# Attention core: row maxima ahead of the low part, and six score products in one step

## The chip, the cores and the metric

One core of a Trainium2 chip runs the whole program. The metric is device time in microseconds; the median of a few runs counts.

## The reference

Four layers run one after another on 1250 node rows of 768 features: a relational graph convolution, a top-1 mixture of experts, a graph attention layer, and self-attention with mixed low-rank experts. The change touches only the core of the last layer:

```python
qkv = qkv.reshape(b, s, 3, H, head_dim).transpose(2, 0, 3, 1, 4)
q, k, v = (qkv[0], qkv[1], qkv[2])
attn = jax.nn.softmax(jnp.einsum('bhqd,bhkd->bhqk', q, k) * scale, axis=-1)
out = jnp.einsum('bhqk,bhkd->bhqd', attn, v)
```

with 12 heads of 64 features and 1250 rows, which the kernel pads to 10 blocks of 128.

## The kernel before

`attention_phase` works head by head. For each head and each block of 128 queries (a tile `j`, 120 in all) TensorE forms the scores against all 1250 keys in three PSUM banks, two products each (high and low part of the keys), six in all (`scores`, lines 2354 and 2356). VectorE takes the negated maximum of each row (`largest`, line 2474, 128x1250). After the tenth tile of a head two small operations make the shift of all its queries (lines 2481 and 2484), TensorE turns it (`turn_shift`, line 2363), VectorE copies it (`take_shift`, line 2492), and SP copies it into two rows of `q_shift` (line 2329).

The second half of the work goes in steps `n`, 30 to a head: three chunks of query blocks (4, 3 and 3 blocks), each against 10 blocks of keys. In a step TensorE computes the turned scores, keys by queries, with the shift in the same product (`turn`, lines 2375 and 2376); ScalarE takes the exponential (line 2443), and one step behind it the high 16-bit part (`first_part`, line 2435); VectorE takes the low part (`second_part`, line 2498); four steps later TensorE multiplies both parts with the values (`products`, lines 2393, 2395 and 2397). After ten steps VectorE divides and stores a chunk (`evict`, lines 2506, 2509 and 2511).

Scores of the next head run beside the steps of this one: tile `j` belongs to the three steps with `j == NT + (n + AHEAD) // 3`, AHEAD = 10. `part` is `(n + AHEAD) % 3`. Tile 13 falls at steps 0 and 1, tile 119 at 318 and 319. The scores of all tiles of the steps use the same three banks, so a tile's scores wait until the maximum of the tile before is taken (semaphore `most_s`). Each engine executes its instructions in the order in which the loops write them:

```python
for n in range(-AHEAD, HEADS * STEPS + LAG):      # TensorE; LAG = 4
    turn(n); products(n - LAG)
    scores(j, (0, 1) if part == 1 else (2,))      # part 1 or 2
    turn_shift(...)                               # part 1, once a head
for n in ...:                                     # VectorE
    second_part(n - 1)
    take_shift(...)                               # part 1, once a head
    largest(j)                                    # part 2
    evict(...)                                    # n % 10 == 5
```

ScalarE does exponential `n`, then `first_part(n - 1)`. Rings hold the rest apart: three PSUM banks of turned scores, five buffers of exponentials, seven of high and low parts.

Of the kernel before, what the change touches and what calls it, by code (L numbers as in the profile page):

```python
# [13 lines left out]
NT = -(-N // P)  # L14
# [2030 lines left out]
HEADS, HC = 12, 64  # L2045
# [210 lines left out]
def attention_phase(nc, qk_dram, v_rows, v_most, ident, out):  # L2256

    with Phase(nc, "attn") as ph:
        TURNS = [(0, 4), (4, 3), (7, 3)]
        ERING = 5  # L2260
        NC, STEPS = len(TURNS), len(TURNS) * NT
# [37 lines left out]
        def sums_at(h, c):  # L2299


            return (h * NC + c) % 2, 0 if TURNS[c][1] == 4 else 4 * LOW

        def score_banks(j):


            return 3 * (j % 2) if j < NT else 0

        def keys_of(s):
            return P if s < NT - 1 else LAST  # L2310

        with nc.Block() as block:
# [30 lines left out]
            @block.tensor  # L2343
            def _(pe):
                def scores(j, keys):
                    h, t = divmod(j, NT)
                    k, at, bank = h % SETS, slice(t * P, (t + 1) * P), score_banks(j)
                    if t == 0:
                        pe.wait_ge(qk_in[k], (h // SETS + 1) * LOADS * 16)
                    if keys[0] == 0 and j >= (2 if j < NT else 1):  # L2350
                        pe.wait_ge(most_s, j - (j < NT))
                    for b in keys:
                        k0, w = KEYS_AT[b]
                        pe.matmul(banks[:, bank + b, 0:w], q_both[k][:, at], k_twice[k][:, k0:k0 + w],  # L2354
                                  start=True, stop=False)
                        last = pe.matmul(banks[:, bank + b, 0:w], q_both[k][:, at], k_low[k][:, k0:k0 + w],
                                         start=False, stop=True)
                    if keys[-1] == 2:
                        last.then_inc(scored, 1)

                def turn_shift(h):
                    pe.wait_ge(shift_s, 2 * h + 2)
                    pe.transpose(shift_at, shift[:, h % 2, :, :].rearrange("p k t -> p (k t)").bitcast(F32), ident[:, :])\
                        .then_inc(shift_turned, 1)

                def turn(n):
                    h, i = divmod(n, STEPS)
                    c, s = divmod(i, NT)
                    k, (t0, nt), m = h % SETS, TURNS[c], keys_of(s)
                    if i == 0:  # L2370
                        pe.wait_ge(shift_in[k], (h // SETS + 1) * 32)
                    if n >= 3:
                        pe.wait_ge(exp_s, n - 2)
                    to, at = slice(s * P, s * P + m), slice(t0 * P, (t0 + nt) * P)
                    pe.matmul(turned[n % 3][0:m, 0:nt * P], k_twice[k][:, to], q_both[k][:, at], start=True, stop=False)
                    pe.matmul(turned[n % 3][0:m, 0:nt * P], k_ones[k][:, to], q_shift[k][:, at], start=False, stop=True)\  # L2376
                        .then_inc(turned_s, 1)

                def products(n):
                    h, i = divmod(n, STEPS)  # L2380
                    c, s = divmod(i, NT)
                    t0, m = TURNS[c][0], keys_of(s)
                    if n == 0:
                        pe.wait_ge(v_hi_s, NT)
                        pe.wait_ge(v_lo_s, NT)
                        pe.wait_ge(v_step, 4)
                    pe.wait_ge(lo_s, n + 1)
                    bank, first = sums_at(h, c)
                    if s == 0 and h * NC + c >= 2:
                        pe.wait_ge(evicted, h * NC + c - 1)  # L2390
                    for u in range(TURNS[c][1]):
                        at, to = slice(u * P, (u + 1) * P), first + u * LOW
                        pe.matmul(acc[bank][:, to:to + LOW], p_hi[n % RING][0:m, at], values[0:m, s, h, 0:LOW],
                                  start=s == 0 and u == 0, stop=False, skip_group_check=True)
                        pe.matmul(acc[bank][:, to:to + HC], p_hi[n % RING][0:m, at], values[0:m, s, h, LOW:VW],
                                  start=False, stop=False, skip_group_check=True)
                        last = pe.matmul(acc[bank][:, to:to + LOW], p_lo[n % RING][0:m, at], values[0:m, s, h, 0:LOW],
                                         start=False, stop=True, skip_group_check=True)
                    last.then_inc(used, 1)

                pe.wait_ge(v_step, 1)
                pe.transpose(turned[0][0:1, 0:P], v_top[:, :], ident[:, :]).then_inc(v_turned, 1)
                pe.wait_ge(v_step, 2)
                pe.matmul(turned[1][:, 0:1], ones[:, :], v_peak[:, :], start=True, stop=True).then_inc(v_turned, 1)
                pe.wait_ge(v_step, 3)
                pe.wait_ge(ones_s, 2 * SETS)
                for j in range(NT):
                    scores(j, (0, 1, 2))
                for n in range(-AHEAD, HEADS * STEPS + LAG):
                    if 0 <= n < HEADS * STEPS:  # L2410
                        turn(n)
                    if n >= LAG:
                        products(n - LAG)
                    j, part = NT + (n + AHEAD) // 3, (n + AHEAD) % 3
                    if j < HEADS * NT and part:
                        if j % NT == 0 and part == 2:
                            pe.wait_ge(rows_s, j // NT)
                        scores(j, (0, 1) if part == 1 else (2,))
                    if part == 1 and j % NT == 0 and j <= HEADS * NT:
                        turn_shift(j // NT - 1)  # L2420

# [28 lines left out]
            def _(v):  # L2450
# [19 lines left out]
                def largest(j):  # L2470
                    h, t = divmod(j, NT)
                    v.wait_ge(scored, j + 1)
                    bank = score_banks(j)
                    v.tensor_reduce(least[:, h % 2, t:t + 1],  # L2474
                                    banks[:, bank:bank + 3, :].rearrange("p b c -> p (b c)")[:, 0:N], AXX, ALU.max,
                                    negate=True).then_inc(most_s, 1)
                    if t == NT - 1:
                        v.wait_ge(most_s, j + 1)
                        if h >= 2:
                            v.wait_ge(shift_turned, h - 1)  # L2480
                        v.tensor_scalar(shift[:, h % 2, 0, :], least[:, h % 2, :], SHIFT_TOP, None, ALU.add)\
                            .then_inc(shift_s, 1)
                        v.wait_ge(shift_s, 2 * h + 1)
                        v.scalar_tensor_tensor(out=shift[:, h % 2, 1, :], in0=least[:, h % 2, :], scalar=SHIFT_TOP,
                                               in1=shift[:, h % 2, 0, :].bitcast(F32), op0=ALU.add, op1=ALU.subtract)\
                            .then_inc(shift_s, 1)

                def take_shift(h):
                    v.wait_ge(shift_turned, h + 1)
                    if h >= 2:  # L2490
                        v.wait_ge(shift_in[(h - 2) % SETS], ((h - 2) // SETS + 1) * 32)
                    v.tensor_copy(shift_rows[:, h % 2, :], shift_at).then_inc(rows_s, 1)

                def second_part(n):
                    nt = TURNS[n % STEPS // NT][1]
                    m = keys_of(n % NT)
                    v.wait_ge(hi_s, n + 1)
                    v.tensor_tensor(p_lo[n % RING][0:m, 0:nt * P], e[n % ERING][0:m, 0:nt * P],  # L2498
                                    p_hi[n % RING][0:m, 0:nt * P], ALU.subtract).then_inc(lo_s, 1)
# [16 lines left out]
                    largest(j)  # L2516
                    value_low(j)
                for n in range(-AHEAD, HEADS * STEPS + LAG + 2):
                    if 1 <= n <= HEADS * STEPS:
                        second_part(n - 1)  # L2520
                    j, part = NT + (n + AHEAD) // 3, (n + AHEAD) % 3
                    if part == 1 and j % NT == 0 and j <= HEADS * NT:
                        take_shift(j // NT - 1)
                    if part == 2 and j < HEADS * NT:
                        largest(j)
                    if n >= NT + LAG + 1 and n % NT == LAG + 1:
                        g = n // NT - 1
                        evict(g // NC, g % NC)
# [125 lines left out]
```

## Time and profile before

| what | us |
|---|---|
| median of 3 runs | 5164.28 (5163.85 to 5169.02) |
| the profiled execution's own time | 5161.71 |
| its span, first to last instruction | 5160.1 |
| attention core, first maximum to last | 4491.5 to 5025.9 |
| TensorE busy, whole span | 4235.1 (82%) |
| VectorE busy, whole span | 2468.9 (48%) |
| ScalarE busy, whole span | 1286.7 (25%) |

The span is what the trace covers; the own time adds what lies around it. Shares of the whole span are averages over very different stages, so the stage around the change has to be read by itself. Matmuls overlap: one's duration is longer than the distance to the start of the next.

### The profile page before, as it was taken

Reading aid. Unit: us, or ns where it says so; the run is one execution under the profiler, and the core shown is the slowest. Engines: PE = TensorE matmul, PEld = TensorE weight load, DVE = VectorE, ACT = ScalarE, POOL = GpSimd, SP = SyncE. Lnnn points to the kernel's source line nnn. Section 1 sums busy time; section 2 is a strip of 40 time slices with the busy share of each in tenths; the row PEclk is TensorE's granted clock in tenths of the full one; section 3 lists DMA queues with packets and bytes.
Section 4 is the critical chain, followed back from the end, with each engine's and each line's share of the span. In section 5 each row is a group of like instructions: output and inputs, shape, how many; then the busy total and the mean of one; then the engine's idle time right before and its main releaser. Section 6 shows DMA issues by size and latency. Waiting matters only on the chain. (4 is left out here: it accounts for less than half of the span.)

```text
span 5160.1 us, 80043 instructions
## 1 busy us (share of the span) xinstructions
PE 4235.1 (82%) x30415; PEld 3121.7 (60%) x30415; DVE 2468.9 (48%) x4576; ACT 1286.7 (25%) x2773; POOL 394.9 (8%) x604
## 2 busy tenths in 40 slices
PE   4775399999998599999997997877388469777778
PEld 4775255555554355555555886867288357655567
DVE  7764533333333533333334445479623733466764
ACT  2333211111110111111111221278213211155563
POOL 4663000000000000000000000000200300000000
PEclk9887699999999799999998998989699769899999
DMA  1345311111110211111111004244231214312212
GB/s 39 89 91 135 110 52 49 50 51 52 53 52 12 82 53 52 51 51 51 52 51 44 28 19 143 75 122 128 103 111 46 90 59 141 86 42 63 46 38 83
DMA packets 339374, 354.06 MB, mean 69 GB/s; under 512 B 165718, under 2 KB 287768, under 8 KB 338883
## 3 DMA queue, kind: packets, MB, share of 16 engines
q1 hardware_dynamic: 206478, 262.20, 17.5%
q0 software_dynamic: 10528, 52.71, 3.1%
q10 hardware_dynamic: 122004, 34.01, 3.0%
q8 instruction: 265, 4.34, 0.4%
q14 instruction: 99, 0.80, 0.1%
HBM read 271.30 MB, written 77.41 MB: 68 GB/s over the span
## 5 line engine op out<-in xcount | busy, mean ns | idle before, releaser
L819 PE MATMUL rgcn_sums<-rgcn_counts,x_part 128*128 128x512 f16 (+1 forms) x5760 | 1022.3, 339 | 5.3 <-issue 5.3
L819 PEld LDWEIGHTS rgcn_sums<-rgcn_counts,x_part 128*128 128x128 f16 x5760 | 560.9, 98 | 458.5 <-issue 7.6
L791 PE MATMUL rgcn_prod<-rgcn_w_hi,rgcn_m_hi 128*128 128x384 f16 x2160 | 706.4, 327 | 23.1 <-issue 13.6
L791 PE MATMUL rgcn_prod<-rgcn_w_lo,rgcn_m_hi 128*128 128x384 f16 x2160 | 706.2, 327 | 0.0
L791 PE MATMUL rgcn_prod<-rgcn_w_hi,rgcn_m_lo 128*128 128x384 f16 x2160 | 706.1, 327 | 0.0
L849 ACT ACTIVATE rgcn_m_hi<-rgcn_mean 128x512 f16<-128x512 f32 (+1 forms) x324 | 172.7, 551 | 1771.0 <-DVE rgcn_mean L883 1631.9
L894 DVE SCALAR_TENSOR_TENSOR rows<-rgcn_prod,rgcn_unscale,rows 128x384 f32<-128x384 f32 x360 | 221.8, 616 | 576.0 <-PE rgcn_prod L791 576.0
L883 DVE TENSOR_TENSOR rgcn_mean<-rgcn_sums,rgcn_inv 128x512 f32<-128x512 f32 (+1 forms) x288 | 161.0, 587 | 671.3 <-PE rgcn_sums L819 661.4
L204 PE MATMUL adj_acc<-adj_hot_column,adj_hot_source 128*128 128x144 f16 x4000 | 305.3, 237 | 100.7 <-ACT adj_count L360 77.6
L204 PEld LDWEIGHTS adj_acc<-adj_hot_column,adj_hot_source 128*128 128x128 f16 x4000 | 287.0, 103 | 104.8 <-issue 93.0
L791 PEld LDWEIGHTS rgcn_prod<-rgcn_w_hi,rgcn_m_hi 128*128 128x128 f16 x2160 | 211.9, 98 | 165.9 <-issue 15.6
L791 PEld LDWEIGHTS rgcn_prod<-rgcn_w_lo,rgcn_m_hi 128*128 128x128 f16 x2160 | 211.9, 98 | 140.9 <-issue 1.7
L791 PEld LDWEIGHTS rgcn_prod<-rgcn_w_hi,rgcn_m_lo 128*128 128x128 f16 x2160 | 211.9, 98 | 140.9 <-issue 1.7
L2498 DVE TENSOR_TENSOR attn_p_lo<-attn_e,attn_p_hi 128x384 f16<-128x384 f32 (+1 forms) x360 | 206.9, 598 | 157.6 <-ACT attn_p_hi L2435 157.2
L2354 PE MATMUL attn_banks<-attn_k_twice,attn_q_both 128*128 128x512 f32 x360 | 151.8, 422 | 127.8 <-DVE attn_least L2474 114.3
L289 POOL TENSOR_SCALAR adj_hot_column<-adj_ids,adj_rec 128x16 f16<-128x16 f32 x400 | 244.3, 656 | 135.8 <-PE adj_acc L206 121.1
L2443 ACT ACTIVATE attn_e<-attn_banks 128x384 f32<-128x384 f32 (+1 forms) x360 | 194.2, 539 | 240.7 <-PE attn_banks L2376 236.5
L316 DVE TENSOR_SCALAR adj_hot_source<-adj_source_ids,adj_rec 128x1280 f16<-128x1280 f16 x400 | 228.0, 570 | 0.0
L1857 PE MATMUL agg_acc<-gat_xl,agg_p_hi 128*128 128x258 f32 x800 | 171.3, 313 | 59.6 <-DVE agg_p_lo L1798 56.9
L869 DVE TENSOR_TENSOR rgcn_m_lo<-rgcn_mean,rgcn_m_hi 128x512 f16<-128x512 f32 (+1 forms) x324 | 191.0, 589 | 38.6 <-ACT rgcn_m_hi L849 24.9
L2435 ACT ACTIVATE attn_p_hi<-attn_e 128x384 f16<-128x384 f32 (+1 forms) x360 | 204.5, 569 | 0.0
L357 ACT ACTIVATE adj_stage<-adj_acc 128x384 f16<-128x384 f32 x320 | 138.2, 456 | 253.6 <-PE adj_acc L206 127.5
(380 smaller groups left out, 7756.6 us busy)
## 6 DMA issues: line engine op xcount, KB each, us to landing
rgcn_counts<-edge_counts SPq DMA_DIRECT2D x320, 128.0 KB, 2.1
rgcn_w_raw<-L_gnn_W POOLq DMA_DIRECT2D x16, 2304.0 KB, 9.5
edge_counts<-adj_stage ACTq DMA_DIRECT2D x80, 320.0 KB
agg_counts<-all_counts SPq DMA_DIRECT2D x80, 256.0 KB, 2.6
res_none<-no_edge SPq DMA_DIRECT2D x20, 640.0 KB, 4.5
agg_counts<-all_counts SPq DMA_DIRECT2D x90, 128.0 KB, 2.0
experts_raw<-L_ffn_W SPq DMA_DIRECT2D x8, 1152.0 KB, 5.8
rgcn_counts<-edge_counts SPq DMA_DIRECT2D x160, 56.5 KB, 1.8
```

The source lines that it names most:

```text
L204: pe.matmul(acc[:, m // 3, (m % 3) * COLS:(m % 3 + 1) * COLS], source[:, m * P:(m + 1) * P], column, start=first and m % 3 == 0, stop=True ...
L289: pool.tensor_scalar(hot_column[:, (j * EC + c) % NHOT, KEYS:COLS], ids[:, k, KEYS:COLS], rec[:, j % NREC, c, 2:3], None, ALU.is_equal)\
L316: v.tensor_scalar(hot_source[:, (j * EC + c) % NHOT, :], source_ids[:, :], rec[:, j % NREC, c, 0:1], None, ALU.is_equal)\
L791: last = pe.matmul(prod[h][:, 0:HD], a[k][:, f, at], b[w_k][:, f, half(h)], start=f == 0 and b is w_hi and a is m_hi, stop=f == KB - 1 and ...
L819: last = pe.matmul(sums[f][:, 0:width(c)], part[:, s, f * P:(f + 1) * P], counts[:, s % CS, 0:width(c)], start=s == 0 and part is x_hi, st ...
L849: act.activation(m_hi[k][:, f, 0:width(c)], mean[:, f % 2, 0:width(c)], ACT.Copy)\
L869: v.tensor_tensor(m_lo[k][:, f, 0:width(c)], mean[:, f % 2, 0:width(c)], m_hi[k][:, f, 0:width(c)], ALU.subtract).then_inc(m_lo_made, 1)
L894: v.scalar_tensor_tensor(out=out[:, t, half(h)], in0=prod[h][:, 0:HD], scalar=unscale[w_k][:, 0:1], in1=out[:, t, half(h)], op0=ALU.mult, ...
L1857: last = pe.matmul(acc[g % 2 * 4 + k * B + b][:, 0:w], pa[n % 4][:, k * P:(k + 1) * P], x[xb][:, s, at:at + w], start=s == 0 and pa is p_h ...
L2435: act.activation(p_hi[n % RING][0:m, 0:nt * P], e[n % ERING][0:m, 0:nt * P], ACT.Copy).then_inc(hi_s, 1)
L2443: act.activation(e[n % ERING][0:m, 0:nt * P], turned[n % 3][0:m, 0:nt * P], ACT.Exp, scale=HC ** -0.5).then_inc(exp_s, 1)
L2498: v.tensor_tensor(p_lo[n % RING][0:m, 0:nt * P], e[n % ERING][0:m, 0:nt * P], p_hi[n % RING][0:m, 0:nt * P], ALU.subtract).then_inc(lo_s, 1)
```

## The change

TensorE issues all six score products of a tile at part 2, behind that step's turned product and value products, instead of four at part 1 and two at part 2. The wait for `most_s` moves with them, and at the first tile of a head the wait for `rows_s` stands ahead of all six. `turn_shift` keeps its place. VectorE does `take_shift` and `largest` ahead of `second_part(n - 1)` of the same step instead of behind it. The number and form of all instructions stay.

```diff
                     j, part = NT + (n + AHEAD) // 3, (n + AHEAD) % 3
-                    if j < HEADS * NT and part:
-                        if j % NT == 0 and part == 2:
+                    if j < HEADS * NT and part == 2:
+                        if j % NT == 0:
                             pe.wait_ge(rows_s, j // NT)
-                        scores(j, (0, 1) if part == 1 else (2,))
+                        scores(j, (0, 1, 2))
                     if part == 1 and j % NT == 0 and j <= HEADS * NT:
                         turn_shift(j // NT - 1)
...
                 for n in range(-AHEAD, HEADS * STEPS + LAG + 2):
-                    if 1 <= n <= HEADS * STEPS:
-                        second_part(n - 1)
                     j, part = NT + (n + AHEAD) // 3, (n + AHEAD) % 3
                     if part == 1 and j % NT == 0 and j <= HEADS * NT:
                         take_shift(j // NT - 1)
                     if part == 2 and j < HEADS * NT:
                         largest(j)
+                    if 1 <= n <= HEADS * STEPS:
+                        second_part(n - 1)
                     if n >= NT + LAG + 1 and n % NT == LAG + 1:
```

## Rows read from the trace of the kernel before

**Rows 1.** busy time by stretch; columns: us, then each engine's busy us, clock.
```profile
4600.00:4700.00 100.00, 78.33 (x895) 59.23 (x893) 70.01 (x111) 60.28 (x130) 0.00 (x0) 1.00 0.23 54
...
650.00:1000.00 350.00, 348.89 (x2028) 197.78 (x2026) 122.87 (x177) 39.03 (x51) 6.87 (x11) 1.00 0.19 52
```

**Rows 2.** groups by line, 4200 to 5160; after the bar, idle before them.
```profile
L2354 PE MATMUL attn_banks<-attn_k_twice,attn_q_both 128*128 128x512 f32 x360 | 151.8, 422 | 127.8 <-DVE attn_least L2474 114.3 <-DMA attn_k_ones<-attn_qk 12.9 <-DVE attn_shift_rows L2492 0.4
```

**Rows 3.** timeline of TensorE over one score tile; start, duration, instruction, idle before.
```profile
4704.51 0.50 PE L2354 MATMUL attn_banks<-attn_k_twice,attn_q_both 128*128 128x512 f32 x1 [1.01 <-DVE attn_least L2474]
...
4705.55 0.33 PE L2375 MATMUL attn_banks<-attn_q_both,attn_k_twice 128*128 128x384 f32 x1
...
4705.90 0.20 PE L2393 MATMUL attn_banks<-attn_values,attn_p_hi 128*128 128x66 f16 x1
...
4706.18 0.35 PE L2354 MATMUL attn_banks<-attn_k_twice,attn_q_both 128*128 128x226 f32 x1
...
4706.48 0.34 PE L2375 MATMUL attn_banks<-attn_q_both,attn_k_twice 128*128 128x384 f32 x1
...
4707.55 0.20 PE L2393 MATMUL attn_banks<-attn_values,attn_p_hi 128*128 128x66 f16 x1
...
4709.01 0.50 PE L2354 MATMUL attn_banks<-attn_k_twice,attn_q_both 128*128 128x512 f32 x1 [1.02 <-DVE attn_least L2474]
```

**Rows 4.** timeline of ScalarE, same tile.
```profile
4706.10 0.49 ACT L2443 ACTIVATE attn_e<-attn_banks 128x384 f32<-128x384 f32 x1 [1.88 <-PE attn_banks L2376]
...
4706.48 0.51 ACT L2435 ACTIVATE attn_p_hi<-attn_e 128x384 f16<-128x384 f32 x1
```

**Rows 5.** timeline of VectorE, same tile and the next low part.
```profile
4707.03 0.56 DVE L2498 TENSOR_TENSOR attn_p_lo<-attn_e,attn_p_hi 128x384 f16<-128x384 f32 x1 [1.64 <-ACT attn_p_hi L2435]
...
4707.51 1.45 DVE L2474 TENSOR_REDUCE attn_least<-attn_banks 128x1 f32<-128x1250 f32 x1
...
4708.88 0.21 DVE L2506 TENSOR_SCALAR attn_total<-attn_banks,attn_v_scale 128x3 f32<-128x3 f32 x1
...
4709.60 1.02 DVE L2498 TENSOR_TENSOR attn_p_lo<-attn_e,attn_p_hi 128x384 f16<-128x384 f32 x2
```

**Rows 6.** timeline of VectorE: maxima of tiles 12, 13, 20, 110 and 119.
```profile
4524.28 1.46 DVE L2474 TENSOR_REDUCE attn_least<-attn_banks 128x1 f32<-128x1250 f32 x1 [2.57 <-PE attn_banks L2356]
...
4529.25 1.45 DVE L2474 TENSOR_REDUCE attn_least<-attn_banks 128x1 f32<-128x1250 f32 x1
...
4562.63 1.45 DVE L2474 TENSOR_REDUCE attn_least<-attn_banks 128x1 f32<-128x1250 f32 x1
...
4983.74 1.45 DVE L2474 TENSOR_REDUCE attn_least<-attn_banks 128x1 f32<-128x1250 f32 x1
...
5025.86 1.45 DVE L2474 TENSOR_REDUCE attn_least<-attn_banks 128x1 f32<-128x1250 f32 x1
```

**Rows 7.** timeline of TensorE before the steps: first and last product of six.
```profile
4497.61 0.50 PE L2354 MATMUL attn_banks<-attn_k_twice,attn_q_both 128*128 128x512 f32 x1 [0.90 <-DVE attn_least L2474]
...
4498.74 0.28 PE L2356 MATMUL attn_banks<-attn_k_low,attn_q_both 128*128 128x226 f32 x1
```

**Rows 8.** timeline of a four-block chunk, TensorE and VectorE.
```profile
4719.98 0.20 PE L2393 MATMUL attn_banks<-attn_values,attn_p_hi 128*128 128x66 f16 x1
...
4720.35 0.35 PE L2354 MATMUL attn_banks<-attn_k_twice,attn_q_both 128*128 128x226 f32 x1
...
4721.32 0.69 DVE L2498 TENSOR_TENSOR attn_p_lo<-attn_e,attn_p_hi 128x512 f16<-128x512 f32 x1 [1.70 <-ACT attn_p_hi L2435]
```

**Rows 9.** timeline of VectorE at a change of head.
```profile
4700.02 0.17 DVE L2484 SCALAR_TENSOR_TENSOR attn_shift<-attn_least,attn_shift 128x10 fp32r<-128x10 f32 x1
...
4701.24 0.28 DVE L2492 CAST attn_shift_rows<-attn_banks 20x128 fp32r<-20x128 f32 x1
```

**Rows 10.** timeline: rows of head 0 copied, and the first turned product.
```profile
4515.45 1.66 SPq L2329 DMA_DIRECT2D attn_q_shift<-attn_shift_rows  x2
...
4524.04 0.65 PE L2375 MATMUL attn_banks<-attn_q_both,attn_k_twice 128*128 128x512 f32 x1
```

## The prediction

> **What bounds the kernel now.** I read the busy time by stretch first. In the attention core TensorE is busy 78.3 of 100 us at a granted clock of 1.00, VectorE 70.0 and ScalarE 60.3 [rows 1]: no engine is full, so the stage is held by a circle of waits. The groups by line name one side of it: the first score product, line 2354, stood idle 127.8 us, 114.3 of them until a maximum on VectorE, line 2474 [rows 2]. The timelines of the three engines over one tile show the whole circle, and here the reader should follow who is late for whom.
>
> A tile starts when its first four score products start (4704.51). The next turned product can be issued only 1.04 us later [rows 3]. ScalarE takes the exponential of that turned product at 4706.10, and only behind it, in its own order, the high part of the step before, at 4706.48 for 0.51 us [rows 4]. VectorE has idled 1.64 us for exactly that high part; it does the low part at 4707.03, and the maximum, which needs nothing but scores that were finished by about 4706.65, starts behind it at 4707.51 and lasts 1.45 us [rows 5]. The next tile's scores start at 4709.01, after 1.02 us idle [rows 3]. One turn of the circle is 4709.01 - 4704.51 = 4.50 us for three steps. Over a whole head, from the maximum of tile 20 to that of tile 110, nine heads take 4983.74 - 4562.63 = 421.1 us, 46.8 us each [rows 6].
>
> **The change, part by part.** Call a step with part 2 step N. Afterwards TensorE does at N: turn(N), products(N-4), six score products; then two steps without scores. VectorE does: maximum, second_part(N-1), second_part(N), second_part(N+1).
>
> *Scores together.* Six in a row go from 4497.61 to 4498.74 for the last one's start [rows 7], 1.13 us; and its own issue takes at most half of the split pair's 0.30 (4706.18 to 4706.48), an estimate of 0.11: 1.24 us of TensorE's time. Split they take 1.04 + 0.30 = 1.34 [rows 3]. So 0.10 us of issue is saved per tile, and the turned product of step N no longer stands behind four score products. The wait for the maximum before (most_s) moves one step later; it ends long before it is asked for, as will be seen.
>
> *Maximum first.* The cost of both instructions stays. What changes is who queues behind whom: the maximum starts when its scores are there, and the low part of step N-1 starts behind it. Who waits for that low part? products(N-1), which TensorE does at step N+3, right before the next tile's scores. This is the new circle, counted from the first score product at 0: last score product starts 1.13, ends 0.28 later at 1.41 [rows 7]; VectorE starts 0.05 later, as the score products start 0.05 after the end of a maximum [rows 3, 5]: 1.46. Maximum to the next VectorE instruction 4708.88 - 4707.51 = 1.37: 2.83. Low part 0.56 [rows 5]: 3.39. Release and weight load about 0.07: 3.46. products(N-1) of three blocks 4706.18 - 4705.90 = 0.28 [rows 3]: 3.74. Behind other products the first gap of the scores is some 0.02 shorter; I take **3.72** us against 4.50.
>
> The last score product's 0.28 us can be weighed against a rule. TensorE: Matmul & The Clock Gate, section Single matmul latency, in the Trainium skill, gives (398 + N)/2.4 ns at full clock, which for 226 columns is an estimate of 260 ns; the row has 280. By the rule a circle would be 0.02 us shorter, 2 us over the stage.
>
> Is something else later than 3.72? TensorE's own work per tile is 4707.55 + 0.28 - 4704.51 = 3.32 less 0.10, so 3.22 [rows 3]: no, it waits about 0.5 per tile for the low part, once. ScalarE: three steps of about 0.38 + 0.52 [rows 4], 2.7; the high part N-1 is finished some 2 us before VectorE asks for it, since the exponential behind which it stands belongs to a turned product issued before the scores. VectorE: 1.37 + 0.56 + 2 x 0.48 = 2.9, and with an eviction, 4709.60 - 4708.88 = 0.72 [rows 5], 3.6: still inside. These covers are thin for the eviction (0.1); without cover it would cost up to 0.72, three times a head.
>
> *Four-block chunks.* Four tiles of ten in a head have their low part N-1 in a four-block chunk. The low part is 0.69 and products 4720.35 - 4719.98 = 0.37 [rows 8] instead of 0.56 and 0.28: the circle is 3.72 + 0.13 + 0.09 = **3.94**. TensorE's own work there, with wider turned products, comes close to the same, so the wait nearly closes.
>
> *Change of head.* All six scores of a head's first tile now wait for the copy of the shift rows (rows_s), where only the last two did. Behind the last maximum (start 1.46, 1.45 long) stand two small operations of 0.17 with a short wait each [rows 9]: 3.3. Then the low parts N-1 and N, to about 4.25, and take_shift, 0.28 [rows 9], now ahead of the third low part: scores can start at about **4.53** instead of 3.72. That gives back 0.8 per head. turn_shift, queued on TensorE, ends before turn(N+3) has to start or delays it by tenths inside that wait. SP's queue gets the copied rows at the same point, and has about 9.3 us until the next head's first turned product, against 13 before. In the first head issue to use was 4524.04 - 4515.45 = 8.6 us without an idle row in front of that product [rows 10], so it is hidden. Loads of the next head's queries and keys start with its last turned product as before and have more than 20 us.
>
> *Sum.* A head: 5 x 3.72 + 4 x 3.94 + 4.53 = 38.9 instead of 46.8: 7.9 saved. Nine heads: 71.1. Tiles 13 to 20 took 4562.63 - 4529.25 = 33.4 and would take 4 x 3.94 + 2 x 3.72 + 4.53 = 27.7: 5.6, less some tenths at half clock. Tiles 110 to 119 took 5025.86 - 4983.74 = 42.1 and would take 34.4: 7.7 [rows 6]. At the onset, tile 13's maximum followed tile 12's by 4.97 us [rows 6]; it would by 1.50 + 1.41 + 0.05 = 2.96: 2.0 saved. Tile 10's first four scores no longer go ahead of the copy: 1.0 lost (1.04 at full clock, 2.1 at half). Steps behind the last scores are ScalarE's and stay. Together **85 us**. Against the profiled execution's 5161.7 that is 5076.5; the median of the runs is 2.6 higher, 5164.3, so I forecast **5079 us**, 1.65% less.
>
> **The rivals.**
>
> *A. The low part is not the late one, and TensorE becomes the bound.* It would be if the wait of products(N-1) went: then three-block tiles take 3.22. For it: TensorE would be full, which it can be. Against it: the order on VectorE puts the low part behind the maximum in every tile. 5 x 0.5 x 10.6 heads = 27 us more gain: 5052.
>
> *B. The circle closes, but evictions and small misfits come onto it.* 0.72 x 3 x 10.6 = 23 us given back, 5102. For it: only 0.1 us of cover; against it: an eviction stands behind, not ahead of, the low part N-1.
>
> *C. Nothing gained: another wait fills the 4.50.* For that the low part would have to wait for its high part still. It needs the exponential of step N to be issued behind the scores, and it no longer is. 5164.
>
> *D. Slower: the clock.* TensorE's busy share goes from 79% to about 95% in this stage. If the grant fell to half (1.2 GHz), its own work would be 6.4 us in a three-block tile and about 7.8 in a four-block one (twice a circle that it nearly fills), against 4.50 and about 4.97 now (tile 12 to 13, [rows 6]): 5.8 tiles x 1.9 + 4 x 2.8 = 22 us a head, 10.6 heads: +240, 5400. It decides once the mean grant is under 3.22/4.50 = 0.72. Against it: TensorE was busy 348.9 of 350 us elsewhere at 1.00 [rows 1]. TensorE: Matmul & The Clock Gate, section What's actually happening, in the Trainium skill, says that activity releases the throttle; by that rule the change could only help.
>
> **How the numbers follow.** Forecast 0.70, in its own range 5069 to 5090 (the release gaps of 0.05 and 0.07 may each be 0.05 off, 106 tiles). A 0.11, B or a like partial loss 0.11, C 0.04, D or another slowdown 0.04. Under 0.2% (10 us) a measurement of this kernel tells nothing. Faster takes the forecast, A and B: 0.92; same 0.04; slower 0.04. The range for 8 in 10 reaches from A to B: 5050 to 5104.
>
> **What would show it.** Each step right: maxima 3.7 to 3.9 us apart and 4.5 once a head, a head of about 39 us; VectorE idle before the maximum until line 2356, not before the low part; TensorE idle before line 2393 until the low part, about 0.4 us a tile, and hardly any before line 2354; its busy share near 95%. The forecast is wrong if a low part still waits on line 2435 ahead of products(N-1), if line 2354 still waits for the maximum, if evictions lengthen the tiles they fall in, or if the clock leaves 1.00.

## The result and the profile after

| | us |
|---|---|
| before, median of 4 runs | 5165.47 (5163.85 to 5169.02) |
| changed, median of 4 runs | 5075.52 (5072.97 to 5078.60) |
| ratio | 0.9825, 95% interval 0.9808 to 0.9842 |
| span of the profiled executions | 5160.1 before, 5074.2 changed |

The changed kernel is 90 us faster; 85 were forecast. In the profile after, I read the same views in the same order. The busy time by stretch first (stretch, its length, busy us of TensorE, weight loads, VectorE, ScalarE, GpSimd, then the granted clock), which answers to [rows 1]:

```profile
4600.00:4700.00 100.00, 95.75 (x1106) 71.46 (x1105) 85.03 (x134) 71.47 (x156) 0.00 (x0) 1.00 0.35 81
4700.00:4800.00 100.00, 94.53 (x1078) 70.91 (x1077) 84.29 (x137) 69.70 (x156) 0.00 (x0) 1.00 0.25 58
```

TensorE went from 78 to 95 of 100 us and kept its clock at 1.00, which is 2.4 GHz. The groups by line from 4200 us to the end answer to [rows 2]; after the bar stands the idle time before them:

```profile
L2474 DVE TENSOR_REDUCE attn_least<-attn_banks 128x1 f32<-128x1250 f32 x120 | 175.0, 1458 | 84.6 <-PE attn_banks L2356 83.3
...
L2393 PE MATMUL attn_banks<-attn_values,attn_p_hi 128*128 128x66 f16 (+1 forms) x1200 | 149.8, 196 | 14.4 <-DVE attn_p_lo L2498 14.1
...
L2354 PE MATMUL attn_banks<-attn_k_twice,attn_q_both 128*128 128x512 f32 x360 | 140.5, 390 | 23.8 <-DMA attn_k_ones<-attn_qk 13.2 <-DVE attn_least L2474 7.8 <-DVE attn_shift_rows L2492 2.8
```

The idle time ahead of line 2354 fell from 127.8 to 23.8 us, and of the 114.3 us that it waited for a maximum 7.8 are left, all of them ahead of 4530 us, before the stage runs evenly. The maximum itself now waits for the scores (83.3 us). The timeline of TensorE over one three-block tile, for [rows 3]:

```profile
4621.73 0.47 PE L2354 MATMUL attn_banks<-attn_k_twice,attn_q_both 128*128 128x512 f32 x1
...
4622.75 0.26 PE L2354 MATMUL attn_banks<-attn_k_twice,attn_q_both 128*128 128x226 f32 x1
4622.85 0.28 PE L2356 MATMUL attn_banks<-attn_k_low,attn_q_both 128*128 128x226 f32 x1
...
4622.96 0.35 PE L2375 MATMUL attn_banks<-attn_q_both,attn_k_twice 128*128 128x384 f32 x1
...
4623.32 0.20 PE L2393 MATMUL attn_banks<-attn_values,attn_p_hi 128*128 128x66 f16 x1
...
4624.59 0.34 PE L2376 MATMUL attn_banks<-attn_q_shift,attn_k_ones 128*128 128x384 f32 x1
...
4625.14 0.20 PE L2393 MATMUL attn_banks<-attn_values,attn_p_hi 128*128 128x66 f16 x1 [0.22 <-DVE attn_p_lo L2498]
...
4625.42 0.47 PE L2354 MATMUL attn_banks<-attn_k_twice,attn_q_both 128*128 128x512 f32 x1
```

One tile, first score product to first score product, is 4625.42 - 4621.73 = 3.69 us. The six products follow each other and take 4622.96 - 4621.73 = 1.23. What idle time there is stands ahead of line 2393, products(N-1), and ends with a low part. The high part that this low part needs, on ScalarE, for [rows 4]:

```profile
4621.62 0.52 ACT L2435 ACTIVATE attn_p_hi<-attn_e 128x384 f16<-128x384 f32 x1
```

and VectorE, for [rows 5]:

```profile
4623.16 1.46 DVE L2474 TENSOR_REDUCE attn_least<-attn_banks 128x1 f32<-128x1250 f32 x1 [0.92 <-PE attn_banks L2356]
4624.54 1.48 DVE L2498 TENSOR_TENSOR attn_p_lo<-attn_e,attn_p_hi 128x384 f16<-128x384 f32 x3
```

The high part was finished at 4622.14. The low part starts at 4624.54, right behind the maximum, and TensorE's value products follow at 4625.14: 0.60 later. It is the order on VectorE, and no longer ScalarE, that makes it late. The maxima of tiles 12, 13, 20, 110 and 119, for [rows 6]:

```profile
4527.23 1.46 DVE L2474 TENSOR_REDUCE attn_least<-attn_banks 128x1 f32<-128x1250 f32 x1 [2.57 <-PE attn_banks L2356]
...
4530.19 1.46 DVE L2474 TENSOR_REDUCE attn_least<-attn_banks 128x1 f32<-128x1250 f32 x1 [1.50 <-PE attn_banks L2356]
...
4557.81 1.46 DVE L2474 TENSOR_REDUCE attn_least<-attn_banks 128x1 f32<-128x1250 f32 x1 [1.04 <-PE attn_banks L2356]
...
4905.23 1.46 DVE L2474 TENSOR_REDUCE attn_least<-attn_banks 128x1 f32<-128x1250 f32 x1 [1.03 <-PE attn_banks L2356]
...
4939.35 1.46 DVE L2474 TENSOR_REDUCE attn_least<-attn_banks 128x1 f32<-128x1250 f32 x1 [0.82 <-PE attn_banks L2356]
```

Nine heads take 4905.23 - 4557.81 = 347.4 us, 38.6 each, against 46.8. The change of head, for [rows 9] (VectorE's second small operation, TensorE's turn of the shifts, the copy):

```profile
4593.63 0.17 DVE L2484 SCALAR_TENSOR_TENSOR attn_shift<-attn_least,attn_shift 128x10 fp32r<-128x10 f32 x1
...
4593.86 0.28 PE L2363 MATMUL attn_banks<-ident,attn_shift 128*20 128x128 f32 x1 [0.59 <-DVE attn_shift L2484]
...
4594.66 0.27 DVE L2492 CAST attn_shift_rows<-attn_banks 20x128 fp32r<-20x128 f32 x1
```

TensorE stood 0.59 us ahead of line 2363, and the scores of the next head can only start behind the copy at 4594.66. The copy itself was late because VectorE did two low parts first.

### The profile page after: what moved, and what is told of

Its sections match the earlier page's. It is cut to its first block and busy times, and to the rows that moved or that the text cites. A ratio compares the mean times of both kernels' runs of the same rounds, so it can differ in the third digit from the quotient of the medians.

```text
span 5074.2 us, 80032 instructions
## 1 busy us (share of the span) xinstructions
PE 4219.2 (83%) x30415; PEld 3101.6 (61%) x30415; DVE 2472.5 (49%) x4576; ACT 1276.3 (25%) x2773; POOL 382.3 (8%) x604
## 5 line engine op out<-in xcount | busy, mean ns | idle before, releaser
L289 POOL TENSOR_SCALAR adj_hot_column<-adj_ids,adj_rec 128x16 f16<-128x16 f32 x400 | 231.9, 621 | 146.1 <-PE adj_acc L206 129.5
L2474 DVE TENSOR_REDUCE attn_least<-attn_banks 128x1 f32<-128x1250 f32 x120 | 175.0, 1458 | 84.6 <-PE attn_banks L2356 83.3
```

Of the source, the lines that this page charges most:

```text
L289: pool.tensor_scalar(hot_column[:, (j * EC + c) % NHOT, KEYS:COLS], ids[:, k, KEYS:COLS], rec[:, j % NREC, c, 2:3], None, ALU.is_equal)\
L2474: v.tensor_reduce(least[:, h % 2, t:t + 1], banks[:, bank:bank + 3, :].rearrange("p b c -> p (b c)")[:, 0:N], AXX, ALU.max, negate=True).t ...
```

## The experiments

Distances between the maxima of successive tiles, read off the timeline of VectorE in each kernel's trace and averaged over nine heads: of the five three-block distances of a head, of the four that touch its four-block chunk, of the one across a change of head, and their sum.

| kernel | median us | ratio to before, interval | three-block | four-block | change | head |
|---|---|---|---|---|---|---|
| before | | | 4.50 | 4.90 | 4.67 | 46.79 |
| changed | 5075.5 | 0.9825, 0.9808 to 0.9842 | 3.69 | 3.92 | 4.49 | 38.60 |
| scores together alone | 5054.3 | 0.9787, 0.9771 to 0.9803 | 3.45 | 3.68 | 4.50 | 36.47 |
| maximum first alone | 5069.4 | 0.9812, 0.9796 to 0.9829 | 3.71 | 3.84 | 3.85 | 37.76 |
| changed, LAG 5 | 5057.1 | 0.9794, 0.9778 to 0.9810 | 3.43 | 3.74 | 4.49 | 36.56 |
| changed, wait at the last two | 5072.1 | 0.9820, 0.9804 to 0.9837 | 3.69 | 3.92 | 4.11 | 38.22 |
| changed, low part twice | 5136.5 | 0.9943, 0.9928 to 0.9958 | 4.16 | 4.51 | 4.97 | 43.80 |
| scores together, low part twice | 5080.6 | 0.9831, 0.9816 to 0.9846 | 3.72 | 3.95 | 4.49 | 38.90 |
| scores together, copy first, wait at the last two | 5047.9 | 0.9774, 0.9760 to 0.9787 | 3.45 | 3.68 | 4.11 | 36.07 |
| the same, turn of the shifts a step later | 5039.1 | 0.9757, 0.9744 to 0.9771 | 3.45 | 3.68 | 3.57 | 35.54 |

A ratio compares a kernel with runs of the kernel before taken beside it, whose median was between 5163.2 and 5165.5 us. Where the intervals of two kernels overlap, their times alone do not tell them apart, and I go by the head.

**Each half alone.** In the first kernel only TensorE's order is changed; VectorE's loop is that of the kernel before:

```diff
-                    if j < HEADS * NT and part:
-                        if j % NT == 0 and part == 2:
+                    if j < HEADS * NT and part == 2:
+                        if j % NT == 0:
                             pe.wait_ge(rows_s, j // NT)
-                        scores(j, (0, 1) if part == 1 else (2,))
+                        scores(j, (0, 1, 2))
```

> The six score products together, the maximum still behind the low part. Theory 1 (the old circle ran through the turned product that stood behind four scores; the new one runs through the low part behind the maximum): both are gone here. The high part N-1 is ready before the scores end, so the maximum does not wait, and no low part stands behind it. TensorE's own work is left: maxima 3.2 to 3.3 us apart in three-block tiles, 3.9 in four-block ones, about 4.7 once a head; a head of 36.5 us, some 22 us below the changed kernel: 5050 to 5058. Theory 2 (the gain came from the maximum going first, and joining the scores brings only its 0.1 us of issue): no more than 11 us below the kernel before, 5150 to 5160, with the maximum still late behind line 2498.

5054.3 us, below the changed kernel with an interval clear of its interval. A head took 36.47 us where 36.5 was expected. Its busy time in the second stretch, then its list of waits from 4530 to 4920 us (engine and line, what it waited for: us in all, times, longest), and behind it two lines of the same list of the changed kernel:

```profile
4700.00:4800.00 100.00, 98.17 (x1161) 75.81 (x1160) 89.92 (x142) 74.87 (x164) 0.00 (x0) 1.00 0.35 81
```

```profile
DVE attn_p_lo L2498 <- ACT attn_p_hi L2435: 27.4, 96, 1.4
...
PEld attn_banks L2393 <- DVE attn_p_lo L2498: 7.5, 41, 0.3
...
DVE attn_least L2474 <- PE attn_banks L2356: 4.2, 10, 0.4
```

```profile
DVE attn_least L2474 <- PE attn_banks L2356: 58.4, 72, 1.5
...
PEld attn_banks L2393 <- DVE attn_p_lo L2498: 46.5, 116, 0.6
```

TensorE is busy 98 of 100 us. The weight loads' wait for low parts is 7.5 us instead of 46.5. The distances of the maxima vary from 2.96 to 3.93, three-block ones come out longer and four-block ones shorter than expected; their sum over a head is as expected. Most of this is TensorE's own work and not a wait: from 4600 to 4700 us the first score products of successive tiles of one head start 3.30 to 3.94 us apart, and 3.29 to 3.93 in the last kernel of this section, in which TensorE is busy 99.98 us of 100. The maxima vary more than that, probably because VectorE, 90% busy, lags a little and catches up; no run tests this. Theory 2 expected at most 11 us and falls. So joining the scores was enough by itself, and the other half of the change costs some 20 us on top of it (0.9825 - 0.9787 = 0.0038 of 5165).

The second kernel has VectorE's new order and TensorE's old one:

```diff
                 for n in range(-AHEAD, HEADS * STEPS + LAG + 2):
-                    if 1 <= n <= HEADS * STEPS:
-                        second_part(n - 1)
...
                         largest(j)
+                    if 1 <= n <= HEADS * STEPS:
+                        second_part(n - 1)
```

> The maximum ahead of the low part, the scores still split four and two. Theory 1: the maximum starts when the last two scores end, 2.15 us after the first (1.04 + 0.35 + 0.28 + 0.19 + 0.28), and the next scores 1.50 later, 3.65 per three-block tile; the low part has a score group and a turned product more time and is not waited for; four-block tiles are TensorE's own work, 4.0; a head about 38.5, 5070 to 5080, the same as the changed kernel within a few us, but with the idle time ahead of line 2354 (waiting for the maximum) instead of line 2393. Theory 2: also most of the gain, but 10 us less for the lost 0.1 us a tile, 5085.

5069.4 us, just below the 5070 to 5080 of theory 1 and far from the 5085 of theory 2. The three-block tile is 3.71 where 3.65 was expected. The list of waits, same stretch:

```profile
DVE attn_least L2474 <- PE attn_banks L2356: 52.8, 74, 3.4
...
PEld attn_banks L2354 <- DVE attn_least L2474: 16.8, 52, 1.4
...
PEld attn_banks L2393 <- DVE attn_p_lo L2498: 11.5, 57, 0.3
```

The idle time is where theory 1 put it in part: line 2354 waits again for the maximum (16.8 us, in the changed kernel it is not on the list), and line 2393 hardly waits (11.5). The expected head of 38.5 was 0.7 too long: the four-block tiles took 3.84 instead of 4.0, 0.6 a head. Against the changed kernel the head is 0.84 shorter, 0.64 of it at the change of head, where four of the six score products run ahead of the copy and ahead of line 2363. Either half opens the old circle.

**The low part taken off TensorE's way.** The changed kernel, one number different:

```diff
-        SETS, AHEAD, RING, LAG = 3, 10, 7, 4
+        SETS, AHEAD, RING, LAG = 3, 10, 7, 5
```

> The changed kernel with LAG 5 instead of 4: products with the values run five steps behind, so that products(N-1) comes behind the next scores. Theory 1: the wait of line 2393 for the low part goes, 3.2 to 3.3 us in three-block tiles, 3.9 in four-block ones, a head of 36.5 to 37: 5052 to 5060. Rival (the tile is held by the chain scores, maximum, scores or by VectorE's own 2.9 us with latencies): stays at 3.69 and 5075.

5057.1 us and 36.56 a head, both as theory 1 expected; the interval just touches that of the changed kernel, but the head is 2.0 us shorter. The single tiles vary as with the scores alone (3.43 and 3.74 on average, where 3.2 to 3.3 and 3.9 were expected). The same number also moves each eviction one step back. The wait for the low part went from 46.5 to

```profile
PEld attn_banks L2393 <- DVE attn_p_lo L2498: 4.6, 22, 0.3
```

The rival, a circle through scores and maximum, falls: that circle is still there, with the same maximum first, and does not hold the tile at 3.69.

**A dose on the disputed operation.** Each low part N-1 is computed once more ahead of itself, into a scratch tile; nothing of the result changes:

```diff
                     v.wait_ge(hi_s, n + 1)
+                    if n % 3 == 0:
+                        if n:
+                            v.wait_ge(lo_s, n - 1)
+                        v.tensor_tensor(twice[0:m, 0:nt * P], e[n % ERING][0:m, 0:nt * P],
+                                        p_hi[n % RING][0:m, 0:nt * P], ALU.subtract)
```

> The changed kernel, with each third low part (those of the steps N-1, which stand behind the maximum) computed once more ahead of itself, into a scratch tile: 0.48 us more of VectorE in a three-block tile, 0.60 in a four-block one. Theory 1 (this low part lies on the circle that sets the tile): the whole dose shows, 3.69 becomes 4.2, 3.91 becomes 4.5, the change of head 5.0; a head 44.0 instead of 38.6; 57 us more, 5132. Rival (the low part is only the last of several equal waits, or there is slack around it): less than half of the dose, below 5105.

5136.5 us. Three-block tiles 4.16, four-block 4.51, change of head 4.97: each is longer by the whole dose (0.47, 0.59, 0.48). The head grew by 5.2 us where 5.4 was expected. Busy time of one stretch, and the waits for the low part from 4530 to 4890 us (TensorE's lines lie one further down here; line 2504 is the low part, 2498 before):

```profile
4600.00:4700.00 100.00, 83.93 (x950) 62.36 (x949) 85.05 (x143) 61.36 (x137) 0.00 (x0) 1.00 0.24 54
```

```profile
PEld attn_banks L2394 <- DVE attn_p_lo L2504: 79.3, 95, 1.1
...
PE attn_banks L2394 <- DVE attn_p_lo L2504: 49.2, 81, 1.5
```

> The same dose in the kernel that only joins the scores. Theory 1: no circle runs through this low part here, so the dose only fills VectorE, which becomes the bound: about 33.3 us of work a head plus 5.3 is 38.6, against TensorE's 36.5: 2.3 a head, 25 us more, 5079. Rival: the dose costs the same in both orders, 57 us, 5111.

5080.6 us, 38.90 a head: 2.4 more than without the dose, where 2.3 was expected and the rival, the same cost in both orders, would have 5.2. Busy time of one stretch:

```profile
4600.00:4700.00 100.00, 94.45 (x1095) 71.75 (x1093) 96.04 (x159) 71.05 (x156) 0.00 (x0) 1.00 0.35 81
```

VectorE is full at 96 of 100 us. The same dose costs 61 us where it lies on the circle and 23 (by the ratios) to 26 (by the medians) where it only fills the engine.

**The change of head.** The changed kernel with the wait for the copied rows between the score products:

```diff
                     if j < HEADS * NT and part == 2:
+                        scores(j, (0, 1))
                         if j % NT == 0:
                             pe.wait_ge(rows_s, j // NT)
-                        scores(j, (0, 1, 2))
+                        scores(j, (2,))
```

> The changed kernel, but at a head's first tile the wait for the copied shift rows stands ahead of the last two score products, which share its bank, instead of ahead of all six. If that wait costs the 0.8 us a head by which 4.50 stands above 3.69, four products (1.04 us) now run under it: the interval at a change of head 4.50 becomes 3.7 to 3.8, ten heads, 8 us: 5067. If the low parts behind the shift operations set the interval too, it stays near 4.2 to 4.5 and 5072 to 5075.

5072.1 us, as in the second branch, but the change of head took 4.11, so neither branch held as written: 0.38 of the 0.80 came back and 0.42 stayed. The expectation had the low parts ahead of the copy for the rest; the next two kernels show another cause. The first goes back to the scores together alone, puts take_shift ahead of second_part, and keeps the wait ahead of the last two. Against the kernel just shown, only VectorE's loop differs:

```diff
                     if part == 1 and j % NT == 0 and j <= HEADS * NT:
                         take_shift(j // NT - 1)
+                    if 1 <= n <= HEADS * STEPS:
+                        second_part(n - 1)
                     if part == 2 and j < HEADS * NT:
                         largest(j)
-                    if 1 <= n <= HEADS * STEPS:
-                        second_part(n - 1)
```

> Scores joined, low part ahead of the maximum as in the kernel before, the copy of the shift rows ahead of the low part, and at a head's first tile only the last two score products wait for it. Expected: tiles as with the scores alone joined, the change of head 4.1 instead of 4.5 as where the wait was moved in the changed kernel; a head of 36.1, 4 us below the scores alone: 5050. If TensorE's work elsewhere in the head was hidden under that wait, nothing: 5054.

5047.9 us, 36.07 a head, change 4.11, as expected. Between the last maximum and the copy VectorE now does one low part and no longer two: the copy starts 0.56 us behind the start of the second small operation instead of 1.02. The 4.11 did not move, so the low parts do not set it. The last kernel moves line 2363 and its copy from part 1 to part 2, ahead of the first score products:

```diff
+                    if part == 2 and j % NT == 0 and j <= HEADS * NT:
+                        turn_shift(j // NT - 1)
                     if j < HEADS * NT and part == 2:
                         scores(j, (0, 1))
                         if j % NT == 0:
                             pe.wait_ge(rows_s, j // NT)
                         scores(j, (2,))
-                    if part == 1 and j % NT == 0 and j <= HEADS * NT:
-                        turn_shift(j // NT - 1)
...
-                    if part == 1 and j % NT == 0 and j <= HEADS * NT:
+                    if part == 2 and j % NT == 0 and j <= HEADS * NT:
                         take_shift(j // NT - 1)
```

> The same with the turn of the shifts (line 2363) and its copy one step later, right ahead of the first score products of the head, so that TensorE does not stand in its queue behind the two shift operations of VectorE, about 0.8 us a head. Expected: change of head 3.4 to 3.6, a head of 35.6, 5045. If the copy now comes too late for the last two score products, the change of head stays at 4.1 and 5050.

5039.1 us, 6 less than expected; change of head 3.57, head 35.54, both as expected. What was left was TensorE standing in its own queue at line 2363 behind VectorE's two small operations; it cost 0.54 a head, where 0.8 was estimated. Busy time of one stretch:

```profile
4600.00:4700.00 100.00, 99.98 (x1196) 77.65 (x1193) 92.65 (x149) 76.37 (x171) 0.00 (x0) 1.00 0.31 71
```

TensorE is busy 99.98 us of 100: in this stage it is the bound now, as far as this view can tell. Its durations overlap and their ends are modelled, so a full engine in the trace may still have short gaps between its products. This version beats both kernels: it is 2.4% below the kernel before and 36 us below the changed one.

## Why the prediction was right, and where not

- **The old circle.** Borne out. Each half of the change breaks it at another place: the turned product of step N no longer stands behind four scores, or the maximum no longer behind the low part. Either alone brought most of the 90 us.
- **The new circle of 3.72 and 3.94.** Borne out: 3.69 and 3.92. Its sum put the low part's start at 2.83 and products(N-1) at 3.46 from the first score product; they came at 4624.54 - 4621.73 = 2.81 and 3.41. The 0.07 for release and weight load stood in no row of before; with a low part of 0.56 it was 3.41 - 2.81 - 0.56 = 0.04. LAG 5 and the dose show that this is the circle, and not only a wait beside it.
- **The latency of the last score product.** The row after has 0.28 again. TensorE: Matmul & The Clock Gate, section Single matmul latency, in the Trainium skill, states its rule for a single bf16 matmul, and would make it 0.26. The trace agrees for the other product of the pair, which also has 226 columns (4622.75, 0.26), and not for the last one, which is 0.27 or 0.28 at full clock.
- **Evictions (rival B).** They stayed covered: the three-block distances are 3.69 with and without one; of the four-block ones a single one has 3.93 instead of 3.91. The cover of 0.1 was enough.
- **Change of head, 4.53.** Right in size, 4.49. In the changed kernel the copy came behind two low parts, as forecast. The prediction took the wait for it as the whole and let the turn of the shifts cost "tenths inside that wait"; it does, as long as that wait stands. With the wait moved, those tenths were what was left, 0.54 us a head.
- **Rows by DMA.** Hidden as forecast: no kernel here waits for them.
- **The sum.** Nine heads saved 421.1 - 347.4 = 73.7 (71.1 forecast), tiles 13 to 20 saved 33.4 - 27.6 = 5.8 (5.6), tiles 110 to 119 saved 42.1 - 34.1 = 8.0 (7.7). The maximum of tile 13 followed that of tile 12 by 4530.19 - 4527.23 = 2.96 (2.96).
- **The onset was mis-sized.** For tile 10, "1.0 lost" was 1.5: its maximum followed that of tile 9 by 5.54 us instead of 4.06. The timeline shows what happened (VectorE's copy, then the first three score products):

```profile
4516.34 0.27 DVE L2492 CAST attn_shift_rows<-attn_banks 20x128 fp32r<-20x128 f32 x1
...
4516.67 0.79 PE L2354 MATMUL attn_banks<-attn_k_twice,attn_q_both 128*128 128x512 f32 x1 [0.73 <-DVE attn_shift_rows L2492]
...
4517.26 0.63 PE L2356 MATMUL attn_banks<-attn_k_low,attn_q_both 128*128 128x512 f32 x1
...
4517.69 0.63 PE L2354 MATMUL attn_banks<-attn_k_twice,attn_q_both 128*128 128x512 f32 x1
```

TensorE had stood still for 3.61 us ahead of line 2363, and then the products came 4517.69 - 4517.26 = 0.43 apart instead of 0.23: the granted clock was 0.50, which is 1.2 GHz, from 4516.67 to 4519.14. In the kernel before, the first four of the six had been done at a granted 1.00 (4513.70 to 4515.00). That difference is not the change's alone. The kernel with the maximum first alone has the old order of TensorE, and there the same four products ran at 0.50 after as short an idle stretch, and the distance was 5.04. First product of tile 10 in the kernel before, then in that kernel:

```profile
4513.77 0.47 PE L2354 MATMUL attn_banks<-attn_k_twice,attn_q_both 128*128 128x512 f32 x1 [3.27 <-DVE attn_least L2474]
```

```profile
4519.37 0.76 PE L2354 MATMUL attn_banks<-attn_k_twice,attn_q_both 128*128 128x512 f32 x1 [3.29 <-DVE attn_least L2474]
```

At the same half clock the new order costs 5.54 - 5.04 = 0.5; the other 1.0 goes with the moment at which the grant fell in one execution. Of the prediction's two prices, the 2.1 at half clock was too high, and no pair of kernels here shows the 1.0 at full clock by itself. With the wait at the last two only, 4.51 was measured for this interval. All parts of the core together saved 73.7 + 5.8 + 8.0 + 2.0 - 1.5 = 88.0. The profiled spans differ by 85.9, mostly because the core started 1.5 us later in this execution; the kernels here, alike up to that point, started it anywhere between 4490.9 and 4497.1 us.
- **Rival A** did not come about in the changed kernel, whose three-block tiles took 3.69 and not 3.22. Its mechanism is that of the kernel with the scores alone, at 5054 against its price of 5052. That the two are so close is in part luck: TensorE's own three-block tile is 3.29 us at the shortest, so 3.22 was too short, and the price left out what the four-block tiles gave, 3.92 to 3.68. The prediction asked whether the low part could be early enough behind the maximum, and did not ask what the new order of VectorE was still for once the scores stood together.
- **Rival C** did not come about: from 4530 to 4920 us low parts waited 115.4 us for their high parts in the kernel before, and not at all in the changed one.
- **Rival D, the clock.** The grant stayed at 1.00 at 95, 98 and 100 us busy of 100, and it had been 1.00 at 78, so the change had no clock to win or lose in this stage. TensorE: Matmul & The Clock Gate, section What's actually happening, in the Trainium skill, says that activity releases the throttle; the trace agrees at the onset, where the grant was 0.50 behind the idle stretch and 1.00 again (from 4528.7 us) once the steps kept TensorE busy.

## What to carry to other kernels

When no engine is full, find the circle and write it out with every instruction that stands in a queue on it; then ask of each half of a change by itself whether it breaks the circle, since two cures for one circle can close a new one between them. An instruction moved ahead makes another one late: cost the one that is displaced up to who waits for it. And a dose of the suspected operation tells a circle (the whole dose shows) from a full engine (only the excess over its slack).

## What was not expected of the hardware

TensorE ran 99.98 us of 100 busy at a granted clock of 1.00 over whole heads. At the onset the clock fell at slightly different moments of the same work: after 3.27 us idle four score products still ran at 2.4 GHz in the kernel before, and after 3.29 us idle the same four, in the same order, ran at 1.2 GHz in the kernel with the maximum first alone. In the changed kernel, after 3.61 us idle ahead of line 2363, the score products of three tiles ran at 1.2 GHz. These are single executions, so a difference of about 1 us at such a place should not be put down to a change in the kernel.
